# Cross-attention with probabilities turned by DMA through DRAM instead of on TensorE

**Trace summary.** One profiled execution on the slowest core, in us unless ns is written; L12 is line 12 of the kernel. 1 busy time (PEld: TensorE's weight loads), 2 busy tenths in 40 slices (PEclk: granted clock), 3 DMA queues, 4 the chain that ended last, 5 costly groups with the idle time before them and its releaser, 6 DMA issues. The chain is left out here.

```text
span 2666.0 us, 47210 instructions
## 1 busy us (share of the span) xinstructions
PE 2595.6 (97%) x14224; PEld 2301.3 (86%) x14224; DVE 1919.2 (72%) x4557; ACT 1495.6 (56%) x2743; POOL 469.4 (18%) x430
## 2 busy tenths in 40 slices
PE   7887999999999999999999999999999999999999
PEld 6776999999988999999889999998999999986886
DVE  8998777777776777777767777777777777774334
ACT  5664555555565555555655555556555555563221
POOL 5773111111131111111311111113111111100002
PEclk9998999999999999999999999999999999999999
DMA  5455000000031001000310000003000000006410
GB/s 207 181 209 207 19 29 31 31 31 31 31 106 33 32 31 31 31 31 31 106 33 32 31 31 31 31 31 106 33 32 31 31 31 31 31 25 220 168 63 32
DMA packets 101576, 166.84 MB, mean 63 GB/s; under 512 B 6112, under 2 KB 55264, under 8 KB 101504
## 3 DMA queue, kind: packets, MB, share of 16 engines
q1 hardware_dynamic: 101504, 165.92, 18.0%
HBM read 113.47 MB, written 52.43 MB: 62 GB/s over the span
## 5 line engine op out<-in xcount | busy, mean ns | idle before, releaser
L799 PE MATMUL a_s<-a_kT_hl,a_qT_hl 128*128 128x400 f32 (+1 forms) x3072 | 783.5, 368 | 7.4 <-DVE a_chunk_max L658 2.9
L844 PE MATMUL a_o<-a_pT_hl,a_v_hl 128*128 128x512 f32 (+1 forms) x2496 | 720.4, 399 | 1.8 <-DVE a_pT_hl L678 0.8
L589 ACT ACTIVATE a_pT_hl<-a_t 128x512 fp32r<-128x512 f32 (+1 forms) x832 | 488.1, 595 | 279.6 <-PE a_t L819 257.8
L678 DVE TENSOR_TENSOR a_pT_hl<-a_t,a_pT_hl 128x512 fp32r<-128x512 f32 (+1 forms) x832 | 567.2, 685 | 51.1 <-ACT a_pT_hl L589 44.0
L799 PEld LDWEIGHTS a_s<-a_kT_hl,a_qT_hl 128*128 128x128 f32 x3072 | 510.9, 190 | 32.0 <-DVE a_chunk_max L658 17.9
L844 PEld LDWEIGHTS a_o<-a_pT_hl,a_v_hl 128*128 128x128 f32 (+1 forms) x2496 | 458.2, 188 | 61.5 <-DVE a_pT_hl L678 20.6
L658 DVE CUSTOM_DVE_ANT_0 probs<-a_s,a_mask 128x400 f32<-128x400 f32 (+2 forms) x512 | 291.5, 569 | 68.6 <-PE a_s L799 66.7
L658 DVE CUSTOM_DVE_ANT_0 a_probs<-a_s,a_mask 128x400 f32<-128x400 f32 (+2 forms) x512 | 290.2, 573 | 61.9 <-PE a_s L799 53.3
L766 PE MATMUL a_p<-a_ctxT_hl,a_wk_hl 128*128 128x400 f32 (+1 forms) x1536 | 297.1, 349 | 14.1 <-DVE a_ctxT_hl L741 14.1
L766 PEld LDWEIGHTS a_p<-a_ctxT_hl,a_wk_hl 128*128 128x128 f32 x1536 | 279.1, 190 | 20.9 <-issue 14.7
L766 PE MATMUL a_p<-a_ctxT_hl,a_wv_hl 128*128 128x400 f32 (+1 forms) x1536 | 290.3, 348 | 5.0 <-issue 5.0
(11 more groups left out here) (108 smaller groups left out, 2511.1 us busy)
## 6 DMA issues: line engine op xcount, KB each, us to landing
a_qT_hl<-q_scratch SPq DMA_DIRECT2D x64, 512.0 KB, 3.5
q_scratch<-q_out SPq DMA_DIRECT2D x7, 4096.0 KB, 12.4
o_scratch<-a_oT SPq DMA_DIRECT2D x64, 256.0 KB, 2.0
p_o_raw<-o_scratch SPq DMA_DIRECT2D x8, 2048.0 KB, 11.8
q_w_raw<-in_L_xattn_wq SPq DMA_DIRECT2D x8, 1024.0 KB, 14.0
w_raw<-in_L_xattn_wk SPq DMA_DIRECT2D x32, 256.0 KB, 2.9
w_raw<-in_L_xattn_wv SPq DMA_DIRECT2D x32, 256.0 KB, 2.8
p_w_raw<-in_L_xattn_wo SPq DMA_DIRECT2D x8, 1024.0 KB, 5.7
```

The costliest lines, as they stand in the source:

```text
L589: act.activation(pT_hl[0:rows, j % RING, 0, :], bank[0:rows, :], ACT.Copy).then_inc(t_hi, 1)
L678: dve.tensor_tensor(out=dst, in0=src, in1=high.bitcast(F32), op=ALU.subtract).then_inc(t_lo, 1)
L799: last = pe.matmul(s_bank[k % 2][:, 0:width], qT_hl[:, t, a, u * P:(u + 1) * P], kT_hl[:, b, start:start + width], start=i == 0, stop=i == 2)
L844: last = pe.matmul(o_bank[:, :], v_hl[0:rows, a, j, :], pT_hl[0:rows, j % RING, b, :], start=j == 0 and p == 0, stop=j == KTILES - 1 and p ...
```

**Starting point.**

- median time: 2667.89 us
- the profiled execution: 2667.82 us (span 2666.0)
- PE busy: 2595.6 us, 97%
- weight loads of PE: 2301.3 us, 86%
- DVE busy: 1919.2 us, 72%
- ACT busy: 1495.6 us, 56%
- POOL busy: 469.4 us, 18%
- DMA: 166.84 MB, 18.0% of 16 engines' span
- granted clock of PE: 0.99

**Reference program.**

```python
q = rope(layernorm(x) @ wq)            # (4, 32, 256, 128)
k = rope(ctx @ wk); v = ctx @ wv       # (4, 8, 1601, 128), each shared by 4 query heads
p = softmax(q @ k.T / sqrt(128) + mask)
x = x + concat_heads(p @ v) @ wo
x = x + layernorm(x) @ kernel + bias + gated_lora + shared_lora
```

**Modification.** The probabilities of a half (now one buffer in place of two) are cut into two planes of 16-bit halves by ACT and DVE, stored to DRAM, and brought back by transposing DMAs, four key tiles at a time, so that high and low half-words lie side by side again as fp32 with keys on the partitions. ACT copies the high part from there, POOL subtracts for the low part. TensorE turns only the values. Scores are read by DVE in pairs of chunks. A slot has 16 steps with one score chunk each; the weighted sums of a half begin at step 9 of its slot and end in the next one, and the four projection chunks stand at steps 1, 5, 9 and 13. The subtraction for the low part of the keys goes from POOL to DVE, their rotary sum from DVE to POOL, and half of the context splitting from ACT and POOL to DVE.

```diff
-SKP = SK + 1
+SKP = 1604
...
-KCH = [(0, 402, 402), (402, 400, 400), (802, 400, 400), (1202, 400, 399)]
+KCH = [(0, 402, 402), (402, 402, 402), (804, 400, 400), (1204, 400, 397)]
...
+SPAIRS = HPG * NCH // 2
+STEPS = HPG * NCH
...
-TV, TH = -(-KTILES // 4), KTILES
-TG = TV + 2 * TH
+KPAD = KTILES * P
+PGROUPS = -(-KTILES // 4)
+VFILLS = -(-KTILES // 4)
+U16 = mybir.dt.uint16
...
-        probs = [sb("a_probs_0", [P, HPG, SK]), probs_1]
...
+        halves = sb("a_halves", [P, 2, 2, KPAD], U16)
+        pT = sb("a_pT", [P, KTILES, HW])
+        s_bank = [ps(f"a_s{i}", [P, 2, 512]) for i in range(2)]
+        p_bank = [ps(f"a_p{i}", [P, 512]) for i in range(2)]
+        v_bank = ps("a_v", [P, 512])
+        o_bank = ps("a_o", [P, 512])
 
         tab_in = sem("a_tab_in")
...
+        TAIL_J = 7
+        PV_FIRST = STEPS - TAIL_J
+        V_FILL_AT = {1: 0, 3: 1, 5: 2, 7: 3}
+        PROJ_AT = {1: 0, 5: 1, 9: 2, 13: 3}
+
+        def pv_tile(i):
+
+            if i >= PV_FIRST:
+                return 0, i - PV_FIRST
+            if i < KTILES - TAIL_J:
+                return 1, TAIL_J + i
+            return None
+
+        def split_tile(i):
+
+            if i + 2 < STEPS:
+                return pv_tile(i + 2)
+            return 0, TAIL_J + i + 2 - STEPS
...
+            def store_p(n, t, u):
+
+                sp.wait_ge(halved[u], (n + 1) * (2 if u == HPG - 1 else 1))
+                sp.dma_start(p_scratch[t, u, :, :, :], halves[:, u % 2, :, :]).then_inc(p_stored[u], 16)
+
+            def turn_p(n, t, g, heads):
+
+                tiles = slice(4 * g, min(4 * g + 4, KTILES))
+                for u in heads:
+                    if g == 0:
+                        sp.wait_ge(p_stored[u], 16 * (n + 1) + STORED_CREDIT)
+                        sp.sem_inc(sp_passed, 1)
+                if there(n - 1):
+                    sp.wait_ge(p_lo, (n - 1) * KTILES + tiles.stop)
+                    sp.sem_inc(sp_passed, 1)
+                sp.dma_start_transpose(
+                    pT[:, tiles, heads.start * P:heads.stop * P].bitcast(U16),
+                    p_scratch[t, heads.start:heads.stop, :, :, tiles.start * P:tiles.stop * P].rearrange("u q h k -> (u q h) k")
+                    ).then_inc(pT_in[g], 16)
+
+            def slot(hs, t, steps, left, b=0, g=0, nb=0, ng=0, wg=0, refill=None, base=0, masks=False):
+
+                n = 2 * hs + t
+                here = there(n) and left >= 0
+                ahead = there(n + 1) and left >= t
+                for i in steps:
+                    if i == 0 and here:
+                        turn_p(n, t, 0, range(0, HPG - 1))
+                    if i == 1 and masks and t == 1:
+                        sp.wait_ge(s_read, (n + 1) * SPAIRS + READ_CREDIT)
...
+                    if i == 3 and here:
+                        store_p(n, t, HPG - 1)
+                    if i == 5 and here:
+                        turn_p(n, t, 0, range(HPG - 1, HPG))
+                        turn_p(n, t, 1, range(0, HPG))
+                    if i == 6 and here:
+                        turn_p(n, t, 2, range(0, HPG))
+                        turn_p(n, t, 3, range(0, HPG))
...
+                    if i in (8, 12, 15) and ahead:
+                        store_p(n + 1, 1 - t, (8, 12, 15).index(i))
...
+            def low(n, j):
+                rows = key_rows(j)
+                pool.wait_ge(p_hi, n * KTILES + j + 1)
+                pool.tensor_tensor(out=pT_hl[0:rows, j % RING, 1, :], in0=pT[0:rows, j, :],
+                                   in1=pT_hl[0:rows, j % RING, 0, :].bitcast(F32), op=ALU.subtract).then_inc(p_lo, 1)
...
+            def halve(n, u, planes):
+
+                act.wait_ge(exp_done, n * HPG * 2 + 2 * u + 2)
+                act.wait_ge(p_stored[(u + 2) % HPG], 16 * (n + u // 2) + STORED_CREDIT)
+                act.activation(halves[:, u % 2, planes, 0:SKP],
+                               probs[:, u, :].bitcast(U16).rearrange("p (k h) -> p h k", h=2)[:, planes, :],
+                               ACT.Copy).then_inc(halved[u], 1)
+
...
+            def high(n, j):
+
+                rows, group = key_rows(j), j // 4
+                if j % 4 == 0:
+                    act.wait_ge(pT_in[group], 16 * (2 if group == 0 else 1) * (n + 1))
+                used = n * KTILES + j + 1 - RING if j >= RING else (n - 1) * KTILES + [KTILES, KTILES - 2, KTILES - 1][j]
+                after(act, pv_done, used + PV_CREDIT if there(used) else 0)
+                act.activation(pT_hl[0:rows, j % RING, 0, :], pT[0:rows, j, :], ACT.Copy).then_inc(p_hi, 1)
...
+                    if i in (1, 2) and here:
+                        exps(n, t, HPG - 1, i - 1)
+                    if i in (5, 6, 9, 10, 13, 14) and ahead:
+                        exps(n + 1, 1 - t, i // 4 - 1, (i - 1) % 4)
+                    if i == 3 and here:
+                        halve(n, HPG - 1, slice(0, 1))
+                    if i == 7 and ahead:
+                        halve(n + 1, 0, slice(0, 2))
...
+                pair = lambda row: row[:, start:start + 2 * width].rearrange("p (c w) -> p c w", w=width)
+                dve.tensor_tensor_reduce(out=pair(probs[:, u, :]), in0=s_bank[r % 2][:, :, 0:width],
+                                         in1=pair(mask_t[:, t, :]), scale=1.0, scalar=NEG_HUGE,
+                                         op0=ALU.add, op1=ALU.max, accum_out=chunk_max[:, t, u, part:part + 1]).then_inc(s_read, 1)
...
+            def halve(n, u, planes):
+
+                dve.wait_ge(exp_done, n * HPG * 2 + 2 * u + 2)
+                dve.wait_ge(p_stored[(u + 2) % HPG], 16 * (n + u // 2) + STORED_CREDIT)
+                dve.sem_inc(dve_passed, 1)
+                dve.tensor_copy(halves[:, u % 2, planes, 0:SKP],
+                                probs[:, u, :].bitcast(U16).rearrange("p (k h) -> p h k", h=2)[:, planes, :]).then_inc(halved[u], 1)
...
+                    if i == 3 and here:
+                        halve(n, HPG - 1, slice(1, 2))
+                    if i == 11 and ahead:
+                        halve(n + 1, 1, slice(0, 2))
+                    if i == 15 and ahead:
+                        halve(n + 1, 2, slice(0, 2))
...
-                    if j == 0:
-                        pe.wait_ge(exp_done, (n + 1) * HPG * 2)
-                    rows = key_rows(j)
-                    for u in range(HPG):
-                        last = pe.transpose(bank[0:rows, u * P:(u + 1) * P], probs[t][:, u, j * P:j * P + rows], ident[:, :])
-                last.then_inc(t_filled, 1)
...
+            def weighted(n, t, h, j):
+                rows = key_rows(j)
+                if j == 0:
+                    pe.wait_ge(o_done, n + O_CREDIT)
+                if t == 0 and j % 4 == 0:
+                    pe.wait_ge(v_lo, h * VFILLS + j // 4 + 1)
+                pe.wait_ge(p_lo, n * KTILES + j + 1)
+                for p, (a, b) in enumerate(PARTS):
+                    last = pe.matmul(o_bank[:, :], v_hl[0:rows, a, j, :], pT_hl[0:rows, j % RING, b, :],
+                                     start=j == 0 and p == 0, stop=j == KTILES - 1 and p == 2)
+                last.then_inc(pv_done, 1)
+
...
+            def slot(hs, t, steps, left, refilled=None):
+
+                n = 2 * hs + t
+                here = there(n) and left >= 0
+                ahead = there(n + 1) and left >= t
+                for i in steps:
+                    if t == 0 and i in V_FILL_AT and left >= 0:
+                        fill(hs, V_FILL_AT[i])
+                    if ahead:
+                        scores(n + 1, 1 - t, hs + t, i)
+                    back, j = pv_tile(i) or (0, 0)
+                    if pv_tile(i) and there(n - back) and (left >= 0 or back):
+                        weighted(n - back, t if back == 0 else 1 - t, hs if back == 0 or t == 1 else hs - 1, j)
+                    if i in PROJ_AT:
+                        x = PROJ_AT[i]
+                        if t == 0 and left >= 1:
+                            if x < 2:
+                                keys(hs + 1, 2 + x, refilled)
+                            else:
+                                values(hs + 1, x - 2)
+                        if t == 1:
+                            if x < 2 and left >= 1:
+                                values(hs + 1, 2 + x)
+                            if x >= 2 and left >= 2:
+                                keys(hs + 2, x - 2, refilled)
...
+        p_scratch = nc.dram_tensor("p_scratch", (QT, HPG, P, 2, KPAD), U16, kind="Internal").ap()
```

More of the change, by code:

```diff
@@ L49 @@
 NEG_HUGE = -3.4e38
+LOWEST = -3.4028234e38
 NK = LORAS * RANK // P
@@ L377, in attention_stage @@
         k_mul, k_sum, k_hi, k_lo = sem("a_k_mul"), sem("a_k_sum"), sem("a_k_hi"), sem("a_k_lo")
-        t_filled, t_hi, t_lo = sem("a_t_filled"), sem("a_t_hi"), sem("a_t_lo")
+        v_filled, v_hi, v_lo = sem("a_v_filled"), sem("a_v_hi"), sem("a_v_lo")
         s_filled, s_read = sem("a_s_filled"), sem("a_s_read")
```

(188 more changed lines are left out.)

456 lines of the change are left out of this document (191 added, 265 removed).

**After the run.** The edit cost 4.9% of the run time.

The kernel takes 2797.78 us (median of 4 runs, 2792.59 to 2804.12) against 2668.05 us: 1.0488 times the time before, 95% interval [1.0466, 1.051]. It is slower by 130 us. The prediction was 2530 us, with a range of 2400 to 2850.

A forecast was written before the change was run, and what follows sets the result against it. The prediction took TensorE to bound the kernel, busy 1611 of 1620 us before. From 2668 us it took 290 for the turns, added 130 of waits and 20 at the ends: about 2530 us, range 2400 to 2850.

The forecast's parts named there:

- TensorE's gain: Attention stretch: taking the probability turns off TensorE saves 0.35 us per group of four, 832 groups, 290 us in all.
- the waits: Attention stretch: fixed order, with splits two steps ahead, costs 1.5 to 2.5 us per half, some 130 us in all.
- the deeper pipeline: At the ends of the kernel: the longer pipeline adds about 20 us.
- The busy times: Attention, per half: DVE about 25 us, ACT about 25, POOL about 22, all fitting into TensorE's 28.8 us.
- The DMA term: Attention: 6.8 MB more per half, stored and read back, need about 20 us of full DMA use with the rest.
- The strongest way to the other side: Attention: turning transfers at a third of plain rate bound a half at 38 us, kernel about 2970 us; slower overall 0.34.
- Halvings: Cutting probabilities into 16-bit planes on DVE and ACT: 3.4 us per 3208 elements, at 1.04 us per thousand.
- the splits on POOL: Low-part subtractions of turned probabilities on POOL: 13 more per half at 1.29 us each.

**Why the prediction was wrong.**

**The main cause.** The time rose because turning through DRAM put store landings, turn landings and one ordered DMA queue into the loop from one half's scores to the next (a half is 128 query rows of 4 heads, 64 halves in all), and TensorE idles in that loop: 245 of 1620 us in the attention stretch, 5.4 us per half, against 9 us in all before. Of these, 128 us stand in front of weighted sums whose turned probabilities are not there and 71 in front of the turns of the values. When the turns waited for no store, with the same bytes moved, the kernel took 2616 us in place of 2798. With all work done, weighted sums that begin two steps later (a step is a score chunk and, mostly, a weighted sum) and the turns of two of the four groups of key tiles queued behind the next half's first store and query load gave 2652 us. Either edit alone gave nothing (2797 and 2800 us). So two loops of about equal length hold a half: the last head's way to the first weighted sum, and the order of the DMA queue. With the sums later alone a half took 35.7 us, with the queue reordered alone 35.8, with both 33.4, and in the change 35.6.

**TensorE's gain was there, and larger than forecast.** The forecast took 0.35 us off a step for each group of four turns, 290 us in all. Without the turns a step with a weighted sum is 1.24 us where it was 1.68, so 0.44 us went, since the scores behind a turn also took longer (0.63 us to the next start, now 0.54). As an estimate, in full-clock work a half needs 30.2 us of busy time x 0.93 = 28.1 us, where it was 33.7 us: 5.6 us less, about 360 us over 64 halves.

**The term that failed is the waits.** The forecast allowed 1.5 to 2.5 us of waits per half, with every engine under its limit and splits two steps ahead. Measured were 5.4 us of idle time and, since TensorE ran at 1.2 instead of 2.4 GHz after idling (the granted clock was 0.50, and the first projection chunk behind a wait took 4.22 us, otherwise 2.36), by estimate another 2.1 us (7% of 30.2). The sum per half: 33.9 - 5.6 + 5.4 + 2.1 - 0.2 (the idle time of before) = 35.6 us, as measured; the forecast had begun from 33.4 us a half. Between the two profiled spans lie 125 us. From the first finished half to the last the kernel before took 2117.8 us (297.6 to 2415.4) and the change 2213.5 (326.3 to 2539.8): 96 us. The first half is finished 29 us later; that is where the deeper pipeline shows, which the forecast had put at 20 us.

What the forecast lacked was the way of a single head. It compared busy times with the length of a half, which shows only that work fits, not that it arrives. The busy times came out much as forecast: DVE, ACT and POOL work for 24.0, 24.1 and 24.0 us per half, and the forecast had about 25, 25 and 22. But from the store's issue to the landed turn the last head needs some 8 us, and around these lie its scores' reading, exponential, halving and split, in fixed order on busy engines. From its last score chunk to the first weighted sum pass 21.9 us on average in the second half of a pair, and TensorE has work for 16.3 of them (six full steps, four score chunks alone, two projection chunks).

**The DMA term was too small, but it was not the bound.** The forecast put full use of the DMA engines at about 20 us per half, at the price of plain transfers. It is 0.82 x 35.6 = 29 us. That alone would have denied a half of 28 us, yet it doesn't explain 35.6: with three of four tile groups not turned the share was 0.51 and the kernel still took 2729 us. It matters next: with the sums later and the queue reordered the share is 0.91 at 33.4 us per half.

**The strongest way to the other side was named, but with the wrong mechanism.** The forecast's slower case was a turning transfer at a third of the plain rate that bounds the stage, 2970 us. The transfer ran at 209 GB/s at full use of the engines, over half the plain 383, and its latency and its place in the queue cost the time. That 2798 us lies inside the stated range of 2400 to 2850 is luck as far as the mechanism goes.

**What stays open.** No run isolated the halving and the splits as a cause. Halvings were cheaper than forecast (2.15 us on DVE and 2.9 us on ACT for 3208 elements, 3.4 forecast), the splits on POOL dearer (1.49 for 1.29 us). No run took away the 71 us in front of the value turns either; with the sums later and the queue reordered they are still 69. Two things in the code can make them: DVE's fuller order, and that the value turns have one PSUM buffer (`v_bank`), where they had three that they shared with the probability turns, so that each waits for DVE's split of the one before. What bounds the kernel with both edits is open as well: its DMA share of 0.91 suggests throughput, but no run took only that away. With the sums later and one tile group turned, at a share of 0.56, the kernel took 2571 us, 81 less.

**What to carry to other kernels.**

When a step moves from an engine to a round trip through DRAM, follow the last item of a batch from its producer to its first consumer and compare that time with the work the consumer has meanwhile; that all busy shares lie under the limit does not answer it. Then follow the queue in order as a second loop: a small load or store that the next batch waits for must not stand behind long transfers that are not due yet. If one cut of a wait gives nothing, look at which wait grew by as much, and cut both before the first theory is dropped.

**What the runs showed of the hardware.**

**Turned bytes moved at about half the plain rate.** The DMA queue's packets, MB and share of all 16 engines without the turns of three groups (with them, see the page after):

```profile
q1 hardware_dynamic: 413920, 453.53, 50.0%
```

Leaving them out took 602.19 - 453.53 = 148.7 MB and 0.743 x 2790.8 - 0.500 x 2727.5 = 710 us of all 16 engines' time away: 209 GB/s at full use, where the opening stage moves 203 GB/s at a share of 0.53, or 383 GB/s at full use. The turned bytes went in packets of some 250 B (586656 packets fewer without them), so these runs don't tell the turning from the small packets. The Trainium skill, "DMA: Bandwidth & Descriptors", section "Latency and other measured facts", gives 261 GB/s for transposing transfers whose middle dimension is not contiguous; this kernel's are slower than that, and the measurement decides. As an estimate, by that figure the 218 MB of turned bytes (64 x 3.4 MB) would need 836 us, and at 209 GB/s they need 1043 us.

**A DVE copy holds up POOL.** The split on POOL normally takes 1.30 us; one that starts inside a DVE copy of halves ends about 1.15 us after that copy, whenever it began: 138 of the 832 splits did so and took 2.28 us on average. Timelines of both engines in the kernel after:

```profile
947.46 2.66 DVE L812 COPY a_halves<-probs 128x3208 uint16<-128x3208 uint16 x1
```

```profile
948.64 2.62 POOL L614 TENSOR_TENSOR a_pT_hl<-a_pT,a_pT_hl 128x512 fp32r<-128x512 f32 x1 [0.21 <-ACT a_pT_hl L695]
```

The split starts at 948.64, the copy ends at 950.12, and the split ends at 951.26. The Trainium skill, "SBUF — State Buffer", section "SBUF: two separate sides", says that VectorE and GpSimd share one port pair, which a GpSimd operation, or a VectorE operation in a 2-port mode (or one with two SBUF inputs, against a GpSimd operation that reads SBUF), locks for its whole length, so that the later of the two waits. This trace agrees with such a wait (2.62 us, of which 1.48 under the copy); which mode the copy ran in, no run shows. These splits make most of the rise of the mean above the median, 1.49 to 1.30 us.

**16-bit copies are quick on DVE.** 3208 elements, with a stride of two on the source, take 2.15 us on average, 0.67 ns per element, and the shortest copies 1.82 us, where ACT takes 2.86 us; the forecast had taken 1.04 ns from fp32 work on ACT.
